# Two attention layers on one core: TensorE makes the scores of a group three steps ahead instead of two

**Profiler page.** How to read it: one execution, slowest core, us unless ns; L and a number is a source line. 1 busy time by engine, 2 the same in 40 slices (tenths; PEclk the granted TensorE clock), 3 DMA queues, 4 the chain that set the end, 5 groups by cost and what they waited for, 6 DMA issues and landing times.

```text
span 3399.1 us, 146297 instructions
## 1 busy us (share of the span) xinstructions
PE 3174.5 (93%) x65409; PEld 2409.1 (71%) x65409; DVE 2809.2 (83%) x3063; ACT 2741.8 (81%) x3655; POOL 1473.1 (43%) x982
## 2 busy tenths in 40 slices
PE   7957779999999999999999999999999999999998
PEld 4456667777777777777777777777777777776665
DVE  5567678888988898888988888888988888788877
ACT  4467878889888888889888888889888888886564
POOL 5578963444444444444434443444434332233000
PEclk8978989999999999999999999999999999999999
DMA  6589964444544454444544454444544434323221
GB/s 218 176 255 261 280 215 139 134 145 132 176 143 135 148 157 151 140 140 142 168 143 132 150 154 151 142 139 145 164 143 133 137 123 127 96 84 95 80 70 49
DMA packets 311284, 502.33 MB, mean 148 GB/s; under 512 B 28792, under 2 KB 167544, under 8 KB 310648
## 3 DMA queue, kind: packets, MB, share of 16 engines
q1 hardware_dynamic: 310656, 492.96, 47.3%
HBM read 424.67 MB, written 68.19 MB: 145 GB/s over the span
## 4 chain that ended last, share of the span: by engine, by line
PE 62%; ACT 12%; DVE 10%; issue 6%; DMA 2%; POOL 1%; SPq 1%; DVEq 0%; POOLq 0%; ACTq 0%
PE ps_all L1066 18%; PE ps_all L1084 17%; PE ps_all L1048 11%; PE ps_all L1050 8%; ACT steps L1128 7%; PE ps_all L1029 5%; ACT E L1139 4%; DVE plo L1257 4%; DVE E L1248 2%; PE ps_all L1047 2%; DVE mpos L1233 2%; PE ps_all L1000 1%; DMA E<-in_L_gnn_x_dram 1%; PE ps_all L1012 1%; ACT qq L1176 1%
## 5 line engine op out<-in xcount | busy, mean ns | idle before, releaser
L1139 ACT ACTIVATE E<-ps_all,shift 128x1024 f32<-128x1024 f32 x1024 | 1138.5, 1112 | 400.8 <-PE ps_all L1050 360.5
L1128 ACT ACTIVATE steps<-src_bc,dst_up 128x512 fp8e4<-128x512 f32 x2048 | 1347.4, 712 | 12.1 <-DMA src_bc<-src_scratch 12.1
L1257 DVE TENSOR_TENSOR plo<-E 128x1024 f16<-128x1024 f32 x1024 | 1307.4, 1294 | 53.4 <-ACT E L1139 44.4
L1084 PE MATMUL ps_all<-vs,E 128*128 128x65 f16 x16384 | 894.5, 194 | 47.3 <-DVE plo L1257 44.9
L1084 PEld LDWEIGHTS ps_all<-vs,E 128*128 128x128 bf16 x16384 | 805.8, 97 | 97.0 <-DVE plo L1257 46.6
L1084 PE MATMUL ps_all<-vs,plo 128*128 128x65 f16 x8192 | 860.4, 192 | 0.0
L1066 PEld LDWEIGHTS ps_all<-uw,mpos 128*128 128x128 fp8e4 x16384 | 635.1, 98 | 297.8 <-issue 74.4
L1084 PEld LDWEIGHTS ps_all<-vs,plo 128*128 128x128 f16 x8192 | 765.2, 99 | 0.7 <-issue 0.6
L1066 PE MATMUL ps_all<-uw,mpos 128*128 128x65 f16 x16384 | 674.6, 194 | 87.5 <-DVE mpos L1233 83.3
L1048 PE MATMUL ps_all<-qT,kT 128*128 128x512 f16 x2048 | 744.7, 381 | 0.0
L1233 DVE TENSOR_TENSOR mpos<-steps,adjT 128x512 int32<-128x512 int32 x512 | 431.3, 842 | 370.9 <-issue 260.7
(11 more groups left out here) (116 smaller groups left out, 2283.8 us busy)
## 6 DMA issues: line engine op xcount, KB each, us to landing
uw<-uw_scratch SPq DMA_DIRECT2D x256, 520.0 KB, 3.8
vs<-v_scratch SPq DMA_DIRECT2D x256, 260.0 KB, 3.9
kT<-kT_scratch SPq DMA_DIRECT2D x256, 256.0 KB, 3.2
adj_s<-in_adj_dram SPq DMA_DIRECT2D x112, 512.0 KB, 5.2
uw_scratch<-uws SPq DMA_DIRECT2D x16, 1040.0 KB, 4.7
src_bc<-src_scratch SPq DMA_DIRECT2D x64, 256.0 KB, 4.3
adjT_scratch<-strip SPq DMA_DIRECT2D x112, 128.0 KB, 4.2
adjT<-adjT_scratch SPq DMA_DIRECT2D x56, 256.0 KB, 4.3
```

What stands on the lines that cost most here:

```text
L1084: last = nc.tensor.matmul(psO[:, r, :], w, vs[:, jt, half * F1 : (half + 1) * F1], start=(jt == 0 and r == 0 and n == 0), stop=(jt == NT - ...
L1128: last = act.activation(steps[:, p % MASKS, t, :], src_bc[:, s.i, :], ACT.Relu, bias=dst_up[:, jt, s.gh : s.gh + 1], scale=STEP_UP, satura ...
L1139: act.activation(E[:, g % RING, :], psS[g % 2], ACT.Exp, bias=shift[:, s.ab % 2, s.ah : s.ah + 1], scale=SCALE).then_inc(e_ready, 1)
L1257: nc.vector.tensor_tensor(plo[:, g % RING, :], E[:, g % RING, :], Ehi[:, g % RING, :], ALU.subtract).then_inc(plo_done, 1)
```

**Timings so far.**

- time, median of 3 runs: 3404.5 us (3402.89 to 3405.41)
- the profiled execution: its own time, its span: 3400.9 us, 3399.1 us
- PE (TensorE matmul) busy: 3174.5 us, 93%
- DVE (VectorE) busy: 2809.2 us, 83%
- ACT (ScalarE) busy: 2741.8 us, 81%
- POOL (GpSimd) busy: 1473.1 us, 43%
- mean granted TensorE clock: 0.982
- chain that ended last, by engine: PE 62%, ACT 12%, DVE 10%, issue 6%, DMA 2%

**Computes.**

```python
# layer 0: graph attention (GAT), then residual and layer norm
hp = einsum('nd,hdf->hnf', x, W)
f_src, f_dst = einsum('hnf,hf->hn', hp, a[:, :F]), einsum('hnf,hf->hn', hp, a[:, F:])
e = leaky_relu(f_src[:, :, None] + f_dst[:, None, :], 0.2)
att = softmax(where(adj > 0, e, -9e15))
x = layernorm(x + elu(concat_heads(att @ hp)))
# layer 1: masked attention, then residual and layer norm
q, k, v = heads(x) * F ** -0.5, heads(x2), heads(v)
attn = softmax(where(adj > 0, q @ k.T, -9e15))
x = layernorm(x + concat_heads(attn @ v))
```

**Modification.** On TensorE, step `k` makes the scores of group `k + 3` instead of `k + 2`, over the border of a head too; `q_step` comes in step 8 instead of step 9. Where layer 0 has just ended, the group whose first products were made as a pair in the head before is still treated as paired. The buffers, and the programs of ScalarE, VectorE, GpSimd and of the DMA queue, are the same.

```diff
     LAG = H + 2
+    LEAD = 3
...
                     def head(s):
                         for k in range(PAIRS):
-                            if s.att and k + 2 < GROUPS:
-                                scores(s.A, s.i, k + 2, s.masked_anew, s.ab, s.gat)
-                            if s.att_next and k + 2 >= GROUPS:
-                                scores(s.A + 1, 1 - s.i, k + 2 - GROUPS, s.next_masked_anew, s.ab + 1, s.gat)
+                            if s.att and k + LEAD < GROUPS:
+                                scores(s.A, s.i, k + LEAD, s.masked_anew, s.ab, s.gat or (s.gat_before and k + LEAD == 3))
+                            if s.att_next and k + LEAD >= GROUPS:
+                                scores(s.A + 1, 1 - s.i, k + LEAD - GROUPS, s.next_masked_anew, s.ab + 1, s.gat)
                             if s.gat:
                                 gather(s, k)
                             if s.att:
...
-                            if k == 9 and s.att_next:
+                            if k == 8 and s.att_next:
                                 q_step(s)
```

**Effect.** The kernel now needs 5.3% more time.

The kernel became slower: 3584.5 us (median of 4 runs, 3583.98 to 3586.14) against 3405.0 us before, a ratio of 1.0526 (95% interval 1.0513 to 1.0540), or 180 us more. The profiled execution has a span of 3584.4 us, 185 us more than that of the one before (3399.1 us).

What follows compares the result with a forecast made beforehand. TensorE was taken to bound the 54 heads with both layers, ScalarE close behind. Wait 2.4 plus catching up 0.3 less relief 0.8 us per head gave about +97 us in all: 3501 us, between 3450 and 3540 us.

Steps and rivals of the forecast that it cites:

- The wait at the head's start: At a head's start TensorE, needing exponential 3 for group 4's paired scores, stands idle for 2.4 us per head.
- The relief: In weigh(k), one step more for its exponential and low part returns at most 0.8 us per head.
- ScalarE's catching up: ScalarE, started late at a head's start, has strip copies and an elu to catch up with: 0.3 us more per head.
- the wait around the turned queries: Within each head, this wait moves with the scores and stays, so no gain was counted.
- the sum: Over 54 heads, 2.4 + 0.3 - 0.8 = 1.9 us each, 103 us, less a few in the last ten: about +97 us.
- The way that was named for the other side: New wait at a head's start replaces later TensorE waits, leaving 0.8 us relief per head: 3362 us; faster given 0.05.

**Why the prediction had the right cause and too small a loss.**

**The main cause.** TensorE asks for the paired scores of group 4 (whose first products fill both PSUM buffers of the scores, and so need exponential 3 to be done) one step earlier in each head, while ScalarE's copies of the last head's sums still stand after exponential 1. These copies can't start before the last head has been gathered and weighed, and they hold back the exponentials of groups 2 and 3, which TensorE now needs sooner. In the changed kernel TensorE waits there in each of the 52 heads that I followed from border to border (of the 54 that run both layers), 138 us in all, with a median of 2.44 us. With the copies moved one group later, 17.8 of these 138 us were left, and the kernel with the scores three ahead took 3393.5 us instead of 3584.5. Moved one group earlier in the kernel before, they made it 3644.6 us (one run) with no change of the lead at all.

**The wait at the head's start** was forecast at 2.4 us from the order of ScalarE's instructions and their durations before the change. That held: the median is 2.44 us, the mean 138.2 / 52 = 2.66 us. Most of the difference comes from six heads in which the wait was 4.33 us. There ScalarE also writes two parts of the next block's queries, about 0.95 us each, between the copies and exponential 3. The forecast had not counted them; they are 6 x 1.9 = 11 us.

**The relief** was forecast at no more than 0.8 us per head: weighing waits less for VectorE's low parts. It came almost whole. In the 52 heads these waits fell from 37.5 to 2.2 us, 0.7 us per head. Before the change they are found in 23 of the 52 heads; the new wait is in all.

**ScalarE's catching up** was estimated at 0.3 us per head more. The small waits ahead of later paired scores (groups 8, 14 and 2 of the next head) grew by about 19 us in 52 heads, 0.4 us per head. The claim that the wait around the turned queries stays where it is held too: ScalarE's idle time ahead of that copy was 61.2 us in these heads before and 57.3 us after.

**The step that failed** is the sum: it added up the idle times alone (2.4 us of wait, 0.3 us of catching up, less 0.8 us of relief, so 1.9 us per head and 97 us in all). It priced the wait at its own length and left out TensorE's clock. The idle terms come out at (177.9 - 61.4) / 52 = 2.2 us per head, against 1.9 us forecast. But at the end of 43 of the new waits the trace records the granted clock at 1.2 GHz instead of 2.4 GHz, 160 us together between 560 and 3250 us; before the change there was not one such stretch from 560 to 3060 us. The same matmuls took 66.5 us longer in this stage. With ten unread matmuls set into the wait of each head, the clock stayed up and the kernel took 3520.1 us instead of 3584.5, so the low clock cost 64 us, 1.2 us per head. The Trainium skill, "TensorE: Matmul & The Clock Gate", section "HAM oscillation — how this bites in real kernels", describes a kernel that waits for data in every tile and so starts each next tile with the clock halved; this trace agrees for 43 of the 52 waits, with a wait for ScalarE in the place of one for a DMA, and of 2.44 us where that page's is about 3 to 5 us. By the forecast's sum with the measured clock term, 97 + 64 = 161 us; measured were 180 us. Nearly all of the rest is that the idle terms came out larger, (2.24 - 1.9) x 54 = 18 us; the six longer waits are 11 us of it.

**The way that was named for the other side** was that the new wait would only take the place of later ones. It didn't: TensorE's idle time in the stage rose by 118.6 us, and those waits that went (for the low parts) were relief by the change's own means.

**The two parts of the change** were not weighed apart. The queries alone, turned in step 8 with the scores two ahead, made the kernel 19 us faster (3385.5 against 3404.7 us). ScalarE then hardly waits for them, 2.5 us in the whole trace instead of 70.0, and TensorE's idle time in the 52 heads fell from 61.4 to 53.3 us; where the rest of the gain comes from is not shown. With the scores three ahead, ScalarE reaches that copy a step earlier too, and its wait is back: 63.9 us in the whole trace with the copies in the right place.

**What the lead itself is worth.** With the copies in the right place, scores three ahead and the queries in step 8 took 3393.5 us, 8 us more than the queries alone. The intervals of their ratios to the kernel before, 0.9956 to 0.9978 and 0.9931 to 0.9961, overlap, but each of the seven runs (3391.4 to 3396.0 us) is slower than each of the four (3382.9 to 3389.7 us). So the lead gained nothing in total, and more likely cost a little. Against the kernel with the queries alone, TensorE's waits in the 52 heads for the low parts fell from 36.8 to 5.3 us, while those for exponentials rose from 13.8 to 53.2 us. The two buffers for scores are a likely reason, as they are as many as before: the paired scores of group g still need the exponential of group g - 1. That is argued and not shown, as more buffers were not tried. In the ten last heads, where only the masked attention runs and the products aren't paired, the changed kernel did gain 7.6 us (318.6 us before, 311.0 us after); with the queries alone they took 317.3 us, so most of this is the lead's.

**What to carry to other kernels.**

When one engine's program is moved ahead by a step, look at every instruction of its neighbours that stands at a fixed place in the loop and waits for the end of the last round. What counts is the distance in steps between it and what the moved engine asks for next, and it must be moved along. Price a new wait on TensorE by its length and then by what the rows show of the clock behind it: here 2.4 us of wait cost a further 1.2 us per head. A part of a change that shortens a wait by itself, like the earlier turn of the queries, is best timed alone.

**What the runs showed of the hardware that I had not expected.**

With a wait of 2.4 us once in 51 us, and TensorE nearly always busy between, its granted clock fell to half at 43 of the 52 waits, for 160 us together. In the kernel before, with idle pieces of at most 1.5 us that added up to 61.4 us over the same heads, it never fell there. And 2.16 us of matmuls whose output nobody reads, put into each wait, brought the low clock down to 3 stretches (10 us) and the time down by 64 us.
